# Routers with token-order logits and skewed steps, expert weights split in another stage, an unrolled turning stage

### Which function is being tuned?

```python
x = x + L0_gnn(layernorm(x), ...)     # attention over 256 edges
x = x + L0_ffn(layernorm(x), ...)     # 6 experts, top 2; router:
#   rh = relu(f @ router_w1 + router_b1)          (128 -> 64)
#   softmax(rh @ router_w2 + router_b2)           (64 -> 6), top 2, softmax of the two
x = x + L1_gnn(layernorm(x), adj, ...) # two graph layers, then LSTMs over windows of 1 to 4
x = x + L1_ffn(layernorm(x), ...)     # a shared expert and 8 experts, top 2:
#   shared = gelu(x @ W1s + b1s) @ W2s + b2s      (128 -> 512 -> 128)
#   rw = softmax(x @ Wr)                          (128 -> 8), top 2, normalised
#   priv_e = gelu(x @ W1p[e] + b1p[e]) @ W2p[e] + b2p[e]
#   out = shared + sum of the chosen priv_e, weighted
```

### What does the change do?

In the first router the transposes, the hidden product and the logits product each work one group further ahead, as does the normalisation. The turning stage reads Y directly, uses four PSUM banks instead of two and is written out for all 32 groups instead of looped. The second router takes the transposed activations as stationary operand, four products of 8 columns per group, so the logits come out in token order; the copy and the transposes back are gone. GpSimd no longer splits weights: the shared expert's are split by ScalarE and VectorE at the end of the router, and the eight experts' in 16 halves during the shared FFN, one in every other group, loaded half by half into one buffer.

```diff
 # first router, VectorE and TensorE (VectorE and ScalarE loops: ahead=4 -> 5)
-                    if t.has(4):
-                        g, v = t.group(4)
+                    if t.has(5):
+                        g, v = t.group(5)
...
-                    if t.has(3):
-                        turn(pe, *t.group(3), xn, psT, xn_ready, xnT_ready, t_done)
-                    if t.has(1):
-                        g, v = t.group(1)
+                    if t.has(4):
+                        turn(pe, *t.group(4), xn, psT, xn_ready, xnT_ready, t_done)
+                    if t.has(2):
+                        g, v = t.group(2)
...
-                    if t.has(-1):
-                        g, v = t.group(-1)
+                    if t.has(0):
+                        g, v = t.group(0)
 # turning the LSTM's output
-                        nc.scalar.copy(hT[:, u, :], Y[:, cols(g)]).then_inc(h_ready.sem, 1)
...
-                with pe.Fori(0, G // 2) as it:
-                    for u in range(2):
-                        turn(pe, it * 2 + u, u, hT, psT, h_ready, x_ready, t_done)
+                for g in range(G):
+                    if g >= 4:
+                        pe.wait_ge(x_ready.sem, x_ready.done(g - 4))
+                    for b in range(NB):
+                        at = (g * NB + b) * P
+                        last = nc.tensor.transpose(psT[g % 4][:, b * P:(b + 1) * P], Y[:, at:at + P], ident)
+                    last.then_inc(t_done, 1)
...
+                for g in range(G):
+                    dve.wait_ge(t_done, g + 1)
+                    nc.vector.tensor_tensor(X[:, g * W:(g + 1) * W], X[:, g * W:(g + 1) * W], psT[g % 4][:, :], ALU.add)\
+                        .then_inc(x_ready.sem, 1)
+                    if g > 0:
+                        dve.wait_ge(x_ready.sem, x_ready.done(g - 1))
+                        group_stats(g - 1)
 # second router
-            @block.gpsimd
-            def _(pool):
-                for e in range(E1 + 1):
-                    part = parts(e)
-                    full = raw[:, e % 2, :].rearrange("p (l c) -> p l c", l=2)
-                    pool.wait_ge(s_raw[e % 2], 16 * (e // 2 + 1))
-                    nc.gpsimd.tensor_copy(part[:, :, 0, :], full).then_inc(high_ready, 1)
-                    pool.wait_ge(high_ready, e + 1)
-                    nc.gpsimd.tensor_tensor(part[:, :, 1, :], full, part[:, :, 0, :].bitcast(F32), ALU.subtract)\
-                        .then_inc(low_ready, 1)
+                dve.wait_ge(high_ready, 1)
+                nc.vector.tensor_tensor(shared[:, :, 1, :], shared_raw, shared[:, :, 0, :].bitcast(F32), ALU.subtract)
...
-                        nc.scalar.copy(lT[0:E1, v, :], psR[v][0:E1, :]).then_inc(lT_ready.sem, 1)
...
-                        nc.tensor.matmul(psR[v][0:E1, :], cst("wr"), xnT[:, v, :], start=True, stop=True)\
-                            .then_inc(r_done.sem, 1)
...
-                            last = nc.tensor.transpose(psL[v][:, b * E1:(b + 1) * E1], lT[0:E1, v, b * P:(b + 1) * P],
-                                                       ident[0:E1, 0:E1])
+                            last = nc.tensor.matmul(psL[v][:, b * E1:(b + 1) * E1], xnT[:, v, b * P:(b + 1) * P],
+                                                    cst("wr"), start=True, stop=True)
 # shared FFN
+                with sp.Fori(0, 2 * E1) as h:
+                    sp.wait_ge(wlow_ready.sem, wlow_ready.done(h - 1))
+                    sp.dma_start(raw, ffn1[:, 0:E1 * EW].rearrange("p (h c) -> p h c", c=FK * D)[:, bass.ds(h, 1), :])\
+                        .then_inc(raw_loaded, 16)
...
+                def split_low(h):
+                    dve.wait_ge(whigh_ready.sem, whigh_ready.done(h))
+                    nc.vector.tensor_tensor(halves[:, bass.ds(h, 1), 1, :], raw,
+                                            halves[:, bass.ds(h, 1), 0, :].bitcast(F32), ALU.subtract)\
+                        .then_inc(wlow_ready.sem, 1)
...
+                        if k == 3 and t.u == 0 and t.has(0):
+                            split_low(t.it)
...
+                def split_high(h):
+                    act.wait_ge(raw_loaded, h * 16 + 16)
+                    nc.scalar.copy(halves[:, bass.ds(h, 1), 0, :], raw).then_inc(whigh_ready.sem, 1)
...
+                        if k == 3 and t.u == 0 and t.has(0):
+                            split_high(t.it)
```

More of the change, by code:

```diff
@@ L861, in body @@
                                                 bias, ALU.add).then_inc(l_used.sem, 1)
-                over_groups(dve, body, ahead=4, behind=1)
+                over_groups(dve, body, ahead=5, behind=1)
             @block.scalar
@@ L880, in body @@
                             .then_inc(rh_ready.sem, 1)
-                over_groups(act, body, ahead=4, behind=1)
+                over_groups(act, body, ahead=5, behind=1)
             @block.tensor
@@ L905, in body @@
                         last.then_inc(l_done.sem, 1)
-                over_groups(pe, body, ahead=4, behind=1)
+                over_groups(pe, body, ahead=5, behind=1)
         route("0", logits0, prob0, tq0, tw0, mask0, small_t, cst("rank0"), E0, True)
@@ L1585, in build @@
         take = carve()
-        hT = take(2, W)
         with nc.Block() as block:
[L1588 to L1596, removed]
-                    for u in range(2):
-                        g = it * 2 + u
-                        act.wait_ge(t_done.sem, t_done.done(g - 2))
-                        nc.scalar.copy(hT[:, u, :], Y[:, cols(g)]).then_inc(h_ready.sem, 1)
+            t_done = sem("h_t_done")
+            x_ready = steps("h_x_ready", 4)
+            psT = banks[0:4]
             @block.tensor
             def _(pe):
-                t_done.open(pe)
-                with pe.Fori(0, G // 2) as it:
-                    for u in range(2):
-                        turn(pe, it * 2 + u, u, hT, psT, h_ready, x_ready, t_done)
+                for g in range(G):
[5 more added lines that the diff above has]
+                    last.then_inc(t_done, 1)
             @block.vector
@@ L1611, in _ @@
                 x_ready.open(dve)
[L1613 to L1624, removed]
+                for g in range(G):
[5 more added lines that the diff above has]
+                        group_stats(g - 1)
+                dve.wait_ge(x_ready.sem, x_ready.done(G - 1))
+                group_stats(G - 1)
         renew_semaphores()
@@ L1638, in build @@
         take = carve()
-        raw = take(2, EW)
+        raw = take(EW)
         logits1 = take(B, E1)
@@ L1647, in build @@
         xnT = take(2, W)
-        lT = take(2, W)
         with nc.Block() as block:
@@ L1654, in build @@
             xnT_ready = steps("r_xnT_ready", 2)
-            r_done = steps("r_r_done", 2)
-            lT_ready = steps("r_lT_ready", 2)
             l_done = steps("r_l_done", 2)
             l_used = steps("r_l_used", 2)
-            s_raw = [sem(f"s_raw{i}") for i in range(2)]
+            raw_loaded = sem("r_raw_loaded")
             s_bias = sem("s_bias")
             high_ready = sem("r_high_ready")
[L1662 to L1668, removed]
+            psT, psL = banks[0:2], banks[4:6]
+            shared = WS.rearrange("p (l h) c -> p l h c", h=2)
+            shared_raw = raw.rearrange("p (l c) -> p l c", l=2)
             @block.sync
             def _(sp):
+                sp.dma_start(raw, ffn1[:, E1 * EW:(E1 + 1) * EW]).then_inc(raw_loaded, 16)
                 sp.dma_start(biases.rearrange("p a b -> p (a b)"), ffn1[:, (E1 + 1) * EW:FFN1_COLS]).then_inc(s_bias, 16)
-                for e in range(E1 + 1):
-                    if e >= 2:
-                        sp.wait_ge(low_ready, e - 1)
-                    sp.dma_start(raw[:, e % 2, :], ffn1[:, e * EW:(e + 1) * EW]).then_inc(s_raw[e % 2], 16)
                 sp.wait_ge(s_bias, 16)
@@ L1711, in _ @@
                 xnT_ready.open(act)
-                lT_ready.open(act)
                 def body(t):
[L1715 to L1719, removed]
                     if t.has(2):
                         g, v = t.group(2)
-                        act.wait_ge(r_done.sem, r_done.done(g))
+                        act.wait_ge(t_done.sem, t_done.done(g))
                         act.wait_ge(l_done.sem, l_done.done(g - 2))
-                        nc.scalar.copy(lT[0:E1, v, :], psR[v][0:E1, :]).then_inc(lT_ready.sem, 1)
+                        nc.scalar.copy(xnT[:, v, :], psT[v][:, :]).then_inc(xnT_ready.sem, 1)
                 over_groups(act, body, ahead=4)
+                act.wait_ge(raw_loaded, 16)
+                nc.scalar.copy(shared[:, :, 0, :], shared_raw).then_inc(high_ready, 1)
             @block.tensor
             def _(pe):
-                for s in (t_done, r_done, l_done):
+                for s in (t_done, l_done):
                     s.open(pe)
@@ L1735, in body @@
                         turn(pe, *t.group(3), xn, psT, xn_ready, xnT_ready, t_done)
-                    if t.has(0):
```

(29 more changed lines are left out.)

### Where does the old version spend its time?

The page is one execution under the profiler, slowest core; times in us unless marked ns, Lnnn a source line. Parts: engine busy times, 40 slices in busy tenths (PEclk is TensorE's granted clock), DMA queues, the critical chain, the costliest instruction groups (busy, mean ns, idle before and its releaser), DMA issues. The chain is left out here.

```text
span 2756.1 us, 49317 instructions
## 1 busy us (share of the span) xinstructions
PE 2276.0 (83%) x11724; PEld 1832.5 (66%) x11724; DVE 2135.8 (77%) x4629; ACT 1715.1 (62%) x2957; POOL 900.2 (33%) x792
## 2 busy tenths in 40 slices
PE   3997987599999898698898985736777799999970
PEld 2995964477777697577897763325655577777750
DVE  7665965588888787777787889766666699999968
ACT  1551333588888645877887862413333488888865
POOL 0000000477777400000000003027777456666650
PEclk7997998799999999999999985868888899999985
DMA  3000000344444492000000002001111122222229
GB/s 142 0 0 1 0 19 0 94 121 121 120 120 121 119 217 54 0 0 0 0 0 1 0 1 61 8 18 51 50 51 51 47 81 77 80 83 78 79 63 366
DMA packets 138030, 171.92 MB, mean 62 GB/s; under 512 B 16173, under 2 KB 93241, under 8 KB 136697
## 3 DMA queue, kind: packets, MB, share of 16 engines
q1 hardware_dynamic: 115960, 126.70, 16.9%
q0 software_dynamic: 17408, 36.21, 3.8%
q10 hardware_dynamic: 4608, 8.39, 0.8%
HBM read 105.63 MB, written 65.60 MB: 62 GB/s over the span
## 5 line engine op out<-in xcount | busy, mean ns | idle before, releaser
L253 PE MATMUL bank<-t 128*128 128x512 f32 (+1 forms) x2232 | 910.2, 408 | 104.1 <-DVE t L1536 70.1
L255 PE MATMUL bank<-t 128*128 128x512 f32 (+1 forms) x2232 | 867.4, 389 | 0.0
L254 PE MATMUL bank<-t 128*128 128x512 f32 (+1 forms) x2232 | 867.0, 388 | 0.0
L253 PEld LDWEIGHTS bank<-t 128*128 128x128 f32 x2232 | 432.5, 194 | 230.1 <-issue 76.3
L255 PEld LDWEIGHTS bank<-t 128*128 128x128 f32 x2232 | 430.2, 193 | 85.2
L254 PEld LDWEIGHTS bank<-t 128*128 128x128 f32 x2232 | 432.8, 194 | 66.1
L2107 POOL DMA_INDIRECT outs_scratch<-t x288 | 293.9, 1020 | 212.6 <-DMA outs_scratch<-t 106.4
L1503 ACT ACTIVATE t<-bank,t 128x512 f32<-128x512 f32 (+1 forms) x504 | 295.2, 639 | 89.2 <-PE bank L255 66.8
L1872 POOL DMA_INDIRECT rows_scratch<-t x256 | 259.3, 1013 | 187.2 <-DVE t L1909 106.4
L1158 POOL TENSOR_TENSOR t<-t 128x512 fp32r<-128x512 f32 x192 | 262.0, 1370 | 112.6 <-ACT t L1112 112.6
L1704 POOL CAST t<-t 128x1024 fp32r<-128x1024 f32 x9 | 9.4, 1043 | 743.6 <-DMA t<-ffn_dram 743.3
(11 more groups left out here) (256 smaller groups left out, 3920.6 us busy)
## 6 DMA issues: line engine op xcount, KB each, us to landing
t<-mask_scratch SPq DMA_DIRECT2D x192, 256.0 KB, 3.3
rows_scratch<-t SPq DMA_DIRECT2D x72, 264.0 KB, 6.4
t<-rows_scratch SPq DMA_DIRECT2D x72, 264.0 KB, 2.9
t<-outs_scratch SPq DMA_DIRECT2D x32, 512.0 KB, 10.4
X<-xT_dram SPq DMA_DIRECT2D x8, 1024.0 KB, 14.3
out_dram<-X ACTq DMA_DIRECT2D x32, 256.0 KB, 7.5
t<-ffn_dram SPq DMA_DIRECT2D x9, 512.0 KB, 3.5
outs_scratch<-t POOLq DMA_INDIRECT x288
```

Source lines behind the costliest of these rows:

```text
L253: nc.tensor.matmul(dst, w_low, x_high, start=start, stop=False)
L254: nc.tensor.matmul(dst, w_high, x_low, start=False, stop=False)
L255: return nc.tensor.matmul(dst, w_high, x_high, start=False, stop=stop)
```

### What were the times without the change?

| quantity | value |
|---|---|
| time, median of 3 (lowest to highest) | 2764.93 us (2757.38 to 2767.56) |
| time of the profiled execution | 2757.9 us |
| span of the profiled execution | 2756.1 us |
| TensorE matmul busy | 2276.0 us (83%) |
| VectorE busy | 2135.8 us (77%) |
| ScalarE busy | 1715.1 us (62%) |
| GpSimd busy | 900.2 us (33%) |
| granted TensorE clock, mean | 0.909 of full speed |

### What was expected?

Three stages were each taken as bounded by a different engine: second router by TensorE once GpSimd is out, turned LSTM output by VectorE, shared FFN by GpSimd's scatters. 2765 - 27 - 2 + 2 = 2738 us, range 2728 to 2751.

### Did it help?

About level: a run takes 0.3% less time than it did.

The changed kernel takes 2753.64 us (median of 7 runs, 2750.36 to 2757.91); the kernel before, in runs beside it, 2761.91 us (median of 7, 2757.38 to 2767.56). The ratio is 0.997 with a 95% interval of 0.9958 to 0.9982: a gain of about 8 us. The forecast's terms, 27 and 2 us saved and 2 us paid, make a gain of 27 us against the earlier median of 2764.93; the forecast time of 2738 is 24 us under 2761.91.

The account below looks back on a forecast made before the run.

Parts of the forecast that it names:

- The forecast's terms: Whole kernel: second router saves 27 us, turned LSTM output saves 2, disturbed scatters in the shared FFN cost 2.
- the second router's turn: Second router: 0.59 us of transposes plus 0.98 us of loads and products, 1.57 us if TensorE sets it, against 1.96 before.
- the 6 us allowed beside the turns: Second router: low-clock start, pipeline filling and the shared weights' last subtraction add about 6 us to 32 turns' 50 us.
- the forecast 27: Second router stage: 83 us before, 50 us of turns plus about 6 after, so 27 us saved.
- GpSimd's part: Second router: GpSimd's weight splits slow VectorE's normalisations to 1.22 us each, against 0.29 once GpSimd has stopped.
- The first router: First router: no gain, as TensorE was busy 46.00 of 46 us and its work is unchanged.
- The turned LSTM output: Turning stage, bounded by VectorE at 45.56 of 48 us busy: dropping the copy and the loop saves 2 us.
- The conversions moved into the shared FFN: Shared FFN: 16 copies and 16 subtractions fit in idle time beside GpSimd's scatters; 2 us given for disturbed scatters.
- The rival named in the prediction: Shared FFN scatters held up 2 us per pair of groups, router at 2 us a turn: about 2770 us; slower: chance 0.02.

### Why was the prediction wrong?

**What failed.** The forecast was 2738 us with a range of 2728 to 2751, and 2753.64 us was measured. Its direction was right, its size was not: at a ratio of 0.997 the kernel came out within 0.5% of the one before, an outcome that the forecast had given a chance of 0.09. The step that failed is the second router's turn: it was put at 0.59 us of transposes and 0.98 us for the group's four 8-column products with their eight weight loads (a float32 product shows as two records), 1.57 us in all. Both figures came from stretches in which the granted clock was 1.00, and the forecast allowed for a low clock only at the start. The turn took 2.45 us, because the clock stayed at 0.50 through all 80 us of the stage.

From the first normalisation to the last copy of logits the stage took 80.7 us, where 56 were forecast. 32 turns at 0.88 us more are 28 us; of the 6 us allowed beside the turns 2.3 were needed within these ends (80.7 less 32 times 2.45). By the same ends the stage had taken 86.1 us before, where the forecast had counted 83, so it gained 5.4 us of the forecast 27. The rest changes little: the turning stage gained 3.9 us instead of 2, the shared FFN lost 0.6 instead of 2, the ranking lost 2.1 that nobody had forecast, and the axis ahead of them is 0.8 us shorter. The sum is 7.4 us, the difference between the two profiled executions' spans.

**The main cause, as the runs show it.** The new form of the logits' product, four 8-column products with the activations as weights in place of one 512-column product, leaves TensorE at its lower clock (1.2 GHz), and that gives back most of what taking GpSimd out had won. With everything of the change kept but the 512-column product and its small transposes put back, the kernel took 2740.69 us instead of 2753.64: the clock rose to 1.00 within about ten microseconds, a turn took 1.9 to 2.0 us and the router 66.6 us instead of 80.7. With an unused 512-column product added to every turn of the changed kernel, a turn became shorter, 2.34 us instead of 2.45, since the clock rose to 1.00 and the four narrow products with their eight loads took 0.89 us instead of 1.57; the kernel took 2755.70 us. With six such products placed once ahead of the stream the clock reached 1.00, three turns passed at 1.3 us, and then it fell back while TensorE was busy without a gap (2756.62 us). Which property of the narrow stream leaves the clock low, its few columns, its many loads or its transposes, no run separates.

So the busy share, which stood at 10.00 of 10 us in the router of the changed kernel and at 9.7 to 9.8 with the 512-column product, did not tell the level; the form of the work did. In the first router, where each turn holds a 512-column product beside the four narrow ones, the clock was 1.00 in both kernels, and the 0.98 us taken from there hid that condition. The Trainium skill, page "TensorE: Matmul & The Clock Gate", section "What's actually happening", says that the clock is halved by default and released according to how busy the PE has been recently. By the busy share of the profile this trace doesn't agree (10.00 of 10 us at 0.50); it does in two 10 us stretches of the kernel before, whose stream has the wide product: 0.50 while TensorE was busy for 5.35 of 10 us beside GpSimd's work, 1.00 at 9.83 of 10.

**GpSimd's part was right.** The prediction held that VectorE's normalisations took 1.22 us each beside GpSimd's splits and 0.29 without them, and that taking GpSimd out frees them. In the changed kernel they take 1.12 us for four from the first turn on. With GpSimd's splits put back beside the narrow product the kernel took 2769.20 us instead of 2753.64 and the router 98.3 instead of 80.7: they cost 15.6 us. The loading of the weights by DMA, which goes with the splits, is not the cause: in the kernel before a normalisation's record is 0.34 us long (one starts every 0.29 us) while the DMA moved 371 GB/s and GpSimd had not begun, and 2.40 us beside GpSimd's last subtraction of 2.34 us, when the DMA was over. The Trainium skill, page "SBUF — State Buffer", section "Who interferes with whom", says that VectorE in a two-port mode, which a tensor_scalar can enter, and GpSimd take turns at a shared port pair for whole instructions. That a normalisation lasts as long as the subtraction beside it (2.40 and 2.34 us) agrees with it; which mode VectorE ran in no run here shows.

**The two parts add up.** With the wide product, GpSimd's removal is worth 2761.78 - 2740.69 = 21.1 us, in which the turning stage's 3.9 us and 0.8 us of drift ahead of it are contained, so about 16 as an estimate from two profiled executions; with the narrow product it is worth 15.6. The narrow product costs 2753.64 - 2740.69 = 13.0 us without GpSimd and, by the same estimate, 2769.20 - 2761.78 + 4.7 = 12.1 with it.

**The smaller terms.** The first router was to gain nothing, and from its first to its last small product it takes 76.1 us instead of 76.2. The turned LSTM output was to save 2 us and saved 3.9 from the LSTM's end to the next stage: an addition and the statistics now come every 1.37 us (1655.92 to 1657.29 in the trace after) instead of 1.45 on average, and the copy ahead of the first transpose is gone. The conversions moved into the shared FFN were to cost 2 us and cost 0.6, as the scatters of GpSimd set the pace there (339.0 us for 256 of them before, 339.6 after). The end of the router, with the shared weights' subtraction, and the ranking became 2.1 us longer; 1.1 of it passes between the last copy of logits and the ranking's first instruction, where that subtraction (1.22 us) now stands.

**The rival named in the prediction** was a shared FFN held up by the splits together with a router at 2 us a turn. The first half did not come true; the second did and more, but for the clock, not for the 128 rows of the loads: at the full clock the eight 128-row loads of a group with their products took 0.81 to 0.89 us, less than the 0.98 us that eight 64-row loads took in the first router.

### What carries over to other kernels?

A duration read at the full clock holds only if the new instruction stream gets the full clock too: before a wide product is replaced by many loads with few columns, ask what in the stage will still be wide, and time the new form with the granted clock beside it. After such a change look at the clock first, since a TensorE that is 100% busy at 0.50 looks saturated like any other. A rewrite that removes instructions can be beaten by the old form: here the kernel with the wide product kept and only GpSimd moved away is 13 us faster than the whole change.

### What did the runs show of the hardware?

- A stream of 128x128 transposes and 8-column products, with a weight load for each, ran at a granted clock of 0.50 for 80 us though TensorE was busy for 79.32 of 80.90 us; brought to 1.00 by six wide products, it was back at 0.50 less than 5 us after the last of them.
- Added work that nobody reads, 0.96 us of wide product a turn, shortened the turn from 2.45 to 2.34 us, as the clock went from 0.50 to 1.00.
- At a clock of 1.00 a turn of that stream took 1.3 us; at 0.50, 2.45 us: nearly double. The weight loads follow the clock too: one of 128 rows and 128 columns is 0.19 us long in the records at 1.00 and 0.33 us at 0.50.
- A normalisation on VectorE (128x128 float32, 0.34 us alone) took 2.40 us beside a subtraction on GpSimd of 2.34 us, and 0.34 us beside DMA traffic of 371 GB/s.
